# Rows of 2112 bytes at a pitch of 2112, in place of 2052, in the scatter that sorts tokens by expert

### What is the reference?

```python
def _L0_ffn_ref(hidden_states, router_w, gate_w, up_w, down_w):
    router_logits = jnp.einsum('sbh,he->sbe', hidden_states, router_w)
    routing_indices = jnp.argmax(router_logits, axis=-1)
    for e in range(E):
        mask = (routing_indices == e)[..., None]
        g = jnp.einsum('sbh,hi->sbi', hidden_states, gate_w[e])
        u = jnp.einsum('sbh,hi->sbi', hidden_states, up_w[e])
        y = jnp.einsum('sbi,ih->sbh', jax.nn.silu(g) * u, down_w[e])
        out = out + jnp.where(mask, y, jnp.zeros((), out.dtype))
    return out
...
x = x + jnp.tanh(g_xattn[0]) * _L0_xattn_ref(_layernorm(x, axis=-1), ...)
x = x + jnp.tanh(g_ffn[0]) * _L0_ffn_ref(_layernorm(x, axis=-1), ...)
```

### What does the change do?

A row of `sorted_x` in DRAM becomes 528 floats (2112 bytes) long instead of 513 (2052 bytes). The scatter writes all 2112 bytes of a row: the 512 values, the row's number, and 15 floats that the readers do not use (in SBUF they are the start of the next row's values; behind the last group, 15 zeros). The fill with empty rows writes 2112 bytes a row. The tile loads read 513 floats of each row, now at a pitch of 528. In SBUF the space between the gate and up weights grows from 64 to 128 bytes, and GpSimd has one more small memset.

```diff
+    ROW = L + 16
-    sorted_x = nc.dram_tensor("sorted_x", [2 * (G - 2) * P, L + 1], f32)
+    sorted_x = nc.dram_tensor("sorted_x", [2 * (G - 2) * P, ROW], f32)
...
-    place[0] += 4 * G
+    place[0] += (4 * (G + ROW - L) + 31) // 32 * 32
...
-    xn_all = put("xn_all", [P, G, L + 1], f32, [gate_at + 2 * MW * 4])
+    all_at = gate_at + 2 * MW * 4
+    xn_rows = put("xn_rows", [P, G * (L + 1) + ROW - L - 1], f32, [all_at])
+    xn_all = xn_rows[:, 0:G * (L + 1)].rearrange("p (g n) -> p g n", n=L + 1)
...
-    fill = put("fill", [P, L + 1], f32, att)
+    fill = put("fill", [P, ROW], f32, att)
...
-                                      fill[:, :].unsqueeze(1).broadcast_to([P, 2, L + 1])).then_inc(s_zfill, 16)
+                                      fill[:, :].unsqueeze(1).broadcast_to([P, 2, ROW])).then_inc(s_zfill, 16)
...
-                nc.gpsimd.memset(fill[:, L:L + 1], float(NOBODY)).then_inc(s_const, 1)
+                nc.gpsimd.memset(fill[:, L:ROW], float(NOBODY)).then_inc(s_const, 1)
...
+                nc.gpsimd.memset(xn_rows[:, G * (L + 1):], 0.0).then_inc(s_const, 1)
...
-                    in_=xn_all[:, g, :], in_offset=None).then_inc(s_scat[g], 16)
+                    in_=xn_rows[:, g * (L + 1):g * (L + 1) + ROW], in_offset=None).then_inc(s_scat[g], 16)
...
-                    act.dma_start(xs[:, :], sorted_x[blk(t, P), :]).then_inc(s_xs, 16)
+                    act.dma_start(xs[:, :], sorted_x[blk(t, P), 0:L + 1]).then_inc(s_xs, 16)
```

More of the change, by code:

```diff
@@ L134, in flamingo_layer_kernel @@
     id_rows = put("id_rows", [P, 1], i32)
-    xn_all = put("xn_all", [P, G, L + 1], f32, [gate_at + 2 * MW * 4])
+    all_at = gate_at + 2 * MW * 4
+    xn_rows = put("xn_rows", [P, G * (L + 1) + ROW - L - 1], f32, [all_at])
+    xn_all = xn_rows[:, 0:G * (L + 1)].rearrange("p (g n) -> p g n", n=L + 1)
+    assert all_at + 4 * (G * (L + 1) + ROW - L - 1) <= up_at
     low = [raw_at]
```

### What does the profiler show before the change?

How to read it: one execution, slowest core, us unless ns; L and a number is a source line. 1 busy time by engine, 2 the same in 40 slices (tenths; PEclk the granted TensorE clock), 3 DMA queues, 4 the chain that set the end, 5 groups by cost and what they waited for, 6 DMA issues and landing times.

```text
span 727.7 us, 11239 instructions
## 1 busy us (share of the span) xinstructions
PE 662.5 (91%) x3244; PEld 544.2 (75%) x3245; DVE 508.9 (70%) x661; ACT 242.2 (33%) x350; POOL 564.9 (78%) x359
## 2 busy tenths in 40 slices
PE   4899999999999999678188989999999999999993
PEld 4678888888788888567166868887888788888882
DVE  5688888888888886575099968598979838532300
ACT  4534333334344432232123323333333333333330
POOL 1899999999999999018277778798888868775853
PEclk9999999999999999769679999999999999999998
DMA  7146665666555652049676755466666645441110
GB/s 226 55 117 169 165 166 176 172 175 160 159 159 162 167 161 89 29 141 246 137 239 218 244 190 180 155 196 200 234 209 212 198 157 171 148 130 43 43 43 20
DMA packets 50240, 113.88 MB, mean 156 GB/s; under 512 B 5900, under 2 KB 6092, under 8 KB 50224
## 3 DMA queue, kind: packets, MB, share of 16 engines
q1 hardware_dynamic: 41920, 95.68, 43.4%
q0 software_dynamic: 4320, 12.60, 6.3%
q10 hardware_dynamic: 3984, 5.40, 2.6%
HBM read 94.33 MB, written 20.90 MB: 158 GB/s over the span
## 4 chain that ended last, share of the span: by engine, by line
PE 39%; DVE 8%; issue 4%; POOL 4%; DMA 2%; ACT 0%; DVEq 0%; POOLq 0%; ACTq 0%
PE pair L1210 23%; PE bank L1223 13%; POOL sorted_x L950 3%; PE bank L1243 2%; DVE up L1036 2%; DMA sorted_x<-xn_all,pos 1%; DVE down_hi L1036 1%; DVE gate L1036 1%; PE bank L1199 1%; DVE down_lo L1039 1%; DVE up L1039 1%; DVE gate L1039 1%; DMA raw<-down_w 1%; DVE select L889 0%; POOL ys L1144 0%
## 5 line engine op out<-in xcount | busy, mean ns | idle before, releaser
L745 PE MATMUL bank<-kv_hi,strip 128*128 128x512 f32 x640 | 213.7, 403 | 1.2 <-DVE kv_lo L705 1.2
L428 POOL TENSOR_TENSOR kv_lo<-kv,kv_hi 128x2048 fp32r<-128x2048 f32 x31 | 144.6, 4663 | 6.7 <-ACT kv_hi L508 6.6
L745 PEld LDWEIGHTS bank<-kv_hi,strip 128*128 128x128 f32 x640 | 121.0, 189 | 30.3 <-DVE kv_lo L705 1.4
L745 PE MATMUL bank<-kv_lo,strip 128*128 128x512 f32 x320 | 127.5, 399 | 0.0
L634 DVE TENSOR_TENSOR prod<-bank,cT 128x512 f32<-128x512 f32 x128 | 84.9, 683 | 31.8 <-PE bank L745 28.2
L1210 PE MATMUL pair<-gate,xT_hi 128*128 x304 | 98.7, 406 | 5.4 <-DVE xT_lo L1045 2.9
L508 ACT ACTIVATE kv_hi<-kv 128x2048 fp32r<-128x2048 f32 x32 | 61.4, 1920 | 120.4 <-DVE kv L619 100.2
L1210 PE MATMUL pair<-up,xT_hi 128*128 x304 | 95.7, 396 | 3.1 <-DVE up L1039 3.1
L1036 DVE CAST down_hi<-raw 128x1024 fp32r<-128x1024 f32 x32 | 34.5, 1077 | 76.6 <-PE bank L1223 52.5
L619 DVE TENSOR_TENSOR kv<-pair,cK 128x2048 f32<-128x2048 f32 x32 | 73.0, 2280 | 0.4 <-PE pair L720 0.4
L1161 POOL TENSOR_TENSOR hid<-hid,mid 128x1024 f32<-128x1024 f32 x19 | 49.4, 2599 | 30.6 <-ACT mid L1090 30.6
(11 more groups left out here) (157 smaller groups left out, 1133.9 us busy)
## 6 DMA issues: line engine op xcount, KB each, us to landing
strip<-kparts SPq DMA_DIRECT2D x16, 1024.0 KB, 6.0
raw<-gate_w SPq DMA_DIRECT2D x32, 512.0 KB, 3.6
raw<-up_w SPq DMA_DIRECT2D x32, 512.0 KB, 4.5
raw<-down_w SPq DMA_DIRECT2D x32, 512.0 KB, 4.3
sorted_x<-fill SPq DMA_DIRECT2D x14, 513.0 KB, 5.9
xs<-sorted_x ACTq DMA_DIRECT2D x20, 256.5 KB, 2.8
x_in<-x_back SPq DMA_DIRECT2D x16, 256.0 KB, 5.6
cK<-ctx_back SPq DMA_DIRECT2D x16, 256.0 KB, 5.6
```

Source lines behind the costliest of these rows:

```text
L428: nc.gpsimd.tensor_tensor(kv_lo[:, u, hh, :], kv[:, hh, :], kv_hi[:, u, hh, :].bitcast(f32), ALU.subtract).then_inc(s_klo, 1)
L745: last = nc.tensor.matmul(y_bank[lb][:, :], strip[:, u, 2 * hh + t, d * P:(d + 1) * P], v[:, u, hh, mb * COL:(mb + 1) * COL], start=(mb == ...
```

### What were the times without the change?

| what | value |
|---|---|
| time, median of 3 runs | 729.69 us (727.5 to 737.42) |
| profiled execution, its own time | 729.43 us |
| its span in the profile | 727.7 us |
| mean granted TensorE clock, share of full speed | 0.965 |
| TensorE matmul busy | 662.5 us (91%) |
| VectorE / ScalarE / GpSimd busy | 508.9 / 242.2 / 564.9 us |
| DMA, mean over the span | 156 GB/s |

### What was predicted before the run?

The prediction took the DMA engines' landing of the last scatter as the bound: 10.36 us falling to about 4.9, 5.5 us less, nothing added on the path, so 729.7 - 5.5 gives about 724.2 us, range 720.5 to 729.5.

### What happened to the run time?

Change in run time: -1.1%.

| | before | after |
|---|---|---|
| time, median of 22 runs each | 728.92 us | 720.17 us |
| ratio, 95% interval | | 0.9892 (0.9868 to 0.9916) |
| span of the profiled execution | 727.7 us | 717.6 us |
| mean granted TensorE clock | 0.965 | 0.970 |

By the ratio the change takes 7.9 us off (728.92 x 0.0108), 6.1 to 9.6 us by its interval.

The account below looks back on a forecast made before the run.

Parts of the forecast that it names:

- What bounds the kernel there: Wait for the scatter to land: DMA engines, not GpSimd's issue, bound it; a microsecond less should reach the end whole.
- One reading: DMA engines while the scatter lands: busy for the whole of 340 to 355 us, yet moving only some 145 GB/s.
- How much the rate would rise: Scatter of `sorted_x`: from 12.3 to 22 GB/s an engine, so 12.3 us of all engines instead of 21.4.
- The term that was mis-sized: Last scatter: backlog gone, it lands like a single one in about 4.9 us instead of 10.36, 5.5 us less.
- the far end: Last scatter's landing: the tail shrinks to some 3 us, for a time of 722 us.
- The step that failed: Scatter's rows: 2112 bytes begin and end at multiples of 64, so most of the later indirect DMAs' 22 GB/s is expected.
- The rival that was feared: Scatter 0.6 us longer by 2.9% more bytes, first tile 1 to 2 us later: about 732 us; no chance given.

### Why was the prediction right in its time and wrong in its reason?

**The main cause.** Scattered rows of 2052 bytes, packed at a pitch of 2052 (the distance from row to row), kept the DMA engines at about 12 GB/s each, and GpSimd issued scatters faster than they were written; the last of 16 therefore landed 10.36 us after its issue. With rows of 2112 bytes the engines wrote 24.7 GB/s each and the last scatter landed after 2.75 us; the eight formats tried other than 2052 packed all brought 24 to 25 GB/s and 2.7 to 3.3 us. That is 7.6 us off a wait that everything after it inherits: 728.92 to 720.17 us, a ratio of 0.9892. With the rows in DRAM alone put back to 2052 at 2052 the landing was 12.32 us and the time 728.37 us, a ratio of 0.9967. Why packed rows of 2052 bytes are slow stays open.

**What bounds the kernel there: right.** The prediction held that the landing of the last scatter, and not GpSimd's issue, sets the start of the expert stage, and that every microsecond would reach the end. The signal behind the scatters came 9.6 us earlier in the profile (7.6 from the landing, 2.0 from an earlier last issue that is not the change's), and the rest of the span took 368.2 us against 368.7. One reading was too broad: the engines were called busy for the whole of 340 to 355 us, but the row for 350 to 355 us has them at 82%.

**How much the rate would rise: right in size.** The prediction took 22 GB/s an engine from the later indirect DMAs of 2048-byte rows. Measured were 24.7, so the scatter used 10.9 us of all engines (0.243 x 45 us) instead of the 12.3 forecast and the 21.4 of before.

**The term that was mis-sized.** The last landing was forecast at 4.9 us, read from the output stores of the expert stage, for a gain of 5.5 us; it was 2.75 us, for 7.6. Those stores were a poor stand-in, probably because they run while weights are loaded and the last scatter runs alone; that is argued, not tried. The prediction named some 3 us only as the far end. 724.2 us were forecast for 720.17: 2.1 us of the difference are this term, 0.8 us are the kernel before, which took 728.92 us over 22 runs and not the 729.69 over 3 that the sum set out from, and about 1 us is not accounted for. 720.17 lies just under the range of 720.5 to 729.5; by the ratio, on 729.69 us, it is 721.8.

**The step that failed: why the rate would rise.** The size came out by a reason that the runs refute, and that is luck: the later DMAs were a fair measure of what rows of some 2 KiB reach, and all eight other formats tried reached it, aligned or not. The prediction compared the 2052-byte scatter with the later DMAs, said that they differ "above all in length and alignment", and expected the better rate because rows of 2112 bytes "begin and end at multiples of 64". Moved by 4 bytes, so that no row begins or ends at a multiple of 8, the rows of 2112 bytes kept their rate (24.5 GB/s an engine, a landing of 3.31 us, 0.9872 of the time before), and packed rows of 2116 bytes, which begin and end at the same places within 64 bytes as those of 2052, did too (24.3, 2.91 us, 0.9864). The length alone is not it: the scatter of 2052 bytes at a pitch of 2112 ran at 24.1 GB/s with a landing of 2.75 us. Nor is it a pitch near 2 KiB as such: packed rows of 2048 and of 2064 bytes ran at 24.4.

**Where alignment does show.** The fill of `sorted_x`, off the path, lands in 3.8 to 3.9 us where its rows begin and end at multiples of 32 (2048, 2080 and 2112 bytes), in 4.2 to 4.9 us where they do not (2064, 2112 moved by 4 or 16 bytes, 2116, 2052 at 2112), and in 5.9 us at 2052 packed. The Trainium skill, in "Collectives: The Full Stack", section "Rules for kernel authors", asks for buffers aligned to 32 bytes, since that prevents read-modify-write in hardware; it says so of the buffers of collectives, and does not speak of such a fill. The fill's landings agree with a cost at that step, about 0.3 to 1 us in 3.9. The last scatter shows it too, faintly: it landed in 2.73 to 2.75 us where rows begin at multiples of 32, and in 2.89 to 3.31 us where they do not (one profiled execution each). As far as these formats show, alignment has 0.1 to 0.6 us of the 7.6 in it.

**What stays open.** Rows of 2052 bytes cost more than ragged ends do elsewhere, in the fill, a plain DMA, as in the scatter. Among the formats tried they alone combine rows that begin at every multiple of 4 bytes with a last piece of 4 bytes beyond 2048 and with neighbours that follow at once; and where rows lie in blocks larger than 64 bytes was not held fixed. Which of these it takes was not tried: rows of 2052 bytes at a pitch of 2116, or packed rows of 2056 or 2060 bytes, would tell. One sign points to the writing side. The last scatter's landing came 0.4 us after the end of its last packet in the trace where rows begin at multiples of 32, 0.5 to 0.9 us after where they do not, and 1.7 us after in the kernel before (2.4 us with 2052 put back): work goes on behind the packets. That the first four scatters ran at 160 to 170 ns a packet and later ones at up to 521 on average fits a slow drain there that first fills something; that is argued from the packets, not shown.

**The rival that was feared.** The prediction's way to a slower end was more bytes, and tile loads at a pitch that delay the first tile. The tile loads of `sorted_x` landed in 2.9 us in the median against 2.8, no delay of 1 to 2 us, and the 2.9% more bytes were far outweighed by a rate that doubled.

### What carries over to other kernels?

Where a stretch shows the DMA engines busy throughout at a rate far below what the same kernel reaches elsewhere with rows of like size, change the row's format in DRAM and look at the landing of the last transfer: here 12 or more bytes of padding on a row of 2052 were worth 1% of the kernel, and there was nothing to give back, because the wait ended a stage. Once the engines keep up with the issue there was little more to gain: the eight formats that did so took 0.985 to 0.992 of the time before, with overlapping intervals. A comparison of two transfers that differ in several ways finds the size of a gain more safely than its reason; a fixed shift of the whole tensor, at the same length and pitch, isolates alignment.

### What did the runs show of the hardware that was not expected?

- A scatter of 2052-byte rows packed at 2052 bytes ran at 11 to 12 GB/s an engine; those of 2048, 2064, 2080, 2112 and 2116 bytes, packed alike, ran at 24.3 to 24.7.
- The slowness builds up: the first four of 16 scatters at 2052 moved two rows in 160 to 170 ns like all others, later ones in 228 to 521 ns on average and 1840 at most.
- 15 floats more per row, unused, cost the scatter nothing that shows: 24.1 GB/s an engine with 2052 bytes written at a pitch of 2112, 24.7 with 2112.
- Ragged rows made the fill land 0.3 to 1 us later, and rows of 2052 packed 2 us, but its packets took about as long as ever (median 85 to 87 ns, of rows of 2052 to 2116 bytes): the cost shows in the landing and not in the packets' own time.
- A scatter's landing can lag its packets: by 0.4 us where rows begin at multiples of 32 bytes, by 0.5 to 0.9 us where they do not, and by 1.7 to 2.4 us for packed rows of 2052 bytes.
